# Reordering one step of a software pipeline on TensorE: attention between two expert layers

## The edit

The transposition of queries and keys runs eight groups ahead in place of seven. In a step, the second pair of `max_scores` is issued before `values` and no longer after it. `xn` runs twenty steps ahead in place of eighteen, so the pipeline begins at step -20, and `normalise(1)` moves from step -7 to step -6. Each use of bank 7 waits for the use before it.

```diff
@@ -29,8 +29,8 @@
 R_QK = 8
 R_V = 5
 MAX_LEAD = 6
-QKT_LEAD = 7
-FIRST = -18
+QKT_LEAD = 8
+FIRST = -20
 
 def program(nc, x, wqkvT, wpT, g_rms, wrT, br, w1T, b1, w2T, b2,
             ident, before, ones, expert_rank, tile_start, rope_cos, rope_sin, out):
@@ -527,8 +527,7 @@
                 heads = slice(GH * g, GH * (g + 1))
                 if g == 0:
                     pe.wait_ge(hl_ready, b + 1)
-                before7 = [k for k, v in use7.items() if v == use7["qkT", m] - 1]
-                if before7 and before7[0][0] != "qkT":
+                if use7["qkT", m] > 1:
                     pe.wait_ge(emptied7, use7["qkT", m] - 1)
                 for qk in range(2):
                     for tt in range(SEQ_TILES):
@@ -555,8 +554,7 @@
 
             def max_transpose(b):
                 pe.wait_ge(smax_ready, 2 * N_GRP * (b + 1))
-                if not group(N_GRP * b - 2 + MAX_LEAD):
-                    pe.wait_ge(emptied7, use7["nmaxT", b] - 1)
+                pe.wait_ge(emptied7, use7["nmaxT", b] - 1)
                 for tt in range(SEQ_TILES):
                     last = nc.tensor.transpose(PS[:, 7, tt * P:(tt + 1) * P], Smax[:, b % 2, tt, :], I[:])
                 last.then_inc(filled7, 1)
@@ -592,6 +590,7 @@
 
             def y_transpose(b):
                 pe.wait_ge(emptied6, use6["yu", 2 * b + 1])
+                pe.wait_ge(emptied7, use7["yb", b] - 1)
                 for tt in range(SEQ_TILES):
                     for p in range(2):
                         at = (2 * tt + p) * P
@@ -600,8 +599,9 @@
 
             def turn(n):
                 b, c = seq(n, -7), seq(n, 17)
+                if use7["turn", n] > 1:
+                    pe.wait_ge(emptied7, use7["turn", n] - 1)
                 if b >= 0:
-                    pe.wait_ge(emptied7, use7["yb", b])
                     for tt in range(SEQ_TILES):
                         last = nc.tensor.transpose(PS[:, 7, tt * P:(tt + 1) * P], Yn[:, tt, :], I[:])
                 if c >= 0:
@@ -611,7 +611,7 @@
                 last.then_inc(filled7, 1)
 
             def project(b):
-                pe.wait_ge(emptied7, use7["turn", N_GRP * b + 7])
+                pe.wait_ge(emptied7, use7["proj", b] - 1)
                 for tt in range(SEQ_TILES):
                     last = nc.tensor.matmul(PS[:, 7, tt * P:(tt + 1) * P], YnT[:, tt * P:(tt + 1) * P], Wp[:],
                                             start=True, stop=True)
@@ -623,8 +623,6 @@
                     scores(n)
                 if group(n + MAX_LEAD):
                     max_scores(n + MAX_LEAD, 0)
-                elif n % N_GRP != 3 and ("yb", seq(n, -5)) in use7:
-                    pe.wait_ge(emptied7, use7["yb", seq(n, -5)] - 1)
                 if seq(n, -5) >= 0:
                     y_transpose(seq(n, -5))
                 if seq(n, 2) >= 0:
@@ -633,12 +631,12 @@
                     project(seq(n, -8))
                 if ("turn", n) in use7:
                     turn(n)
-                if group(n - 1):
-                    values(n - 1)
                 if group(n + QKT_LEAD) and not group(n - 1):
                     qk_transpose(n + QKT_LEAD)
                 if group(n + MAX_LEAD):
                     max_scores(n + MAX_LEAD, 1)
+                if group(n - 1):
+                    values(n - 1)
                 if group(n + QKT_LEAD) and group(n - 1):
                     qk_transpose(n + QKT_LEAD)
                 if seq(n, 16) >= 0:
@@ -1081,15 +1079,17 @@
                     residual(seq(n, -8))
                 if group(n + MAX_LEAD):
                     maxima(n + MAX_LEAD, 1)
-                if seq(n, 18) >= 0:
-                    xn(seq(n, 18))
+                if seq(n, 20) >= 0:
+                    xn(seq(n, 20))
                 if n == -13:
                     reload(1, 4)
                     layernorm(2)
                 if seq(n, 13) >= 0:
                     sums(seq(n, 13))
-                if seq(n, 11) >= 0:
+                if seq(n, 11) >= 0 and n != -7:
                     normalise(seq(n, 11))
+                if n == -6:
+                    normalise(1)
                 if n in (1, 3, 5, 7):
                     reload(4 + n // 2, 5 + n // 2)
                 if n == 9:
```

## The computation

```python
x = x + 0.5 * ffn(layernorm(x), ...)     # x: 16 sequences x 256 tokens x 128
x = x + attn(layernorm(x), ...)          # 16 heads of 8
x = x + 0.5 * ffn(layernorm(x), ...)

def attn(x, wq, wk, wv, wproj, g_rms):
    q, k, v = (heads of x @ wq.T, x @ wk.T, x @ wv.T)
    q, k = rope(rms(q)), rope(rms(k))
    scores = einsum('bhtd,bhsd->bhts', q, k) * hd ** -0.5 + 1.0
    y = einsum('bhts,bhsd->bhtd', softmax(scores, -1), v)
    return y.transpose(0, 2, 1, 3).reshape(B, T, C) @ wproj.T

def ffn(x, Wr, br, W1, b1, W2, b2):      # 8 experts, 128 -> 512 -> 128
    e = argmax(x @ Wr.T + br)            # one expert per token
    return relu(x @ W1[e].T + b1[e]) @ W2[e].T + b2[e]
```

## Where the time went without the edit

| | |
|---|---|
| time, median of 3 (lowest to highest) | 662.95 us (660.92 to 663.55) |
| the profiled execution's own time, its span | 659.18 us, 657.4 us |
| busy over the span: PE, DVE, ACT, POOL | 75%, 57%, 48%, 46% |
| 300 to 360 us (attention): PE, DVE, ACT, POOL busy of 60 us | 56.97, 50.75, 50.01, 30.69 us |
| 190 to 240 us (attention fills up): PE, DVE, ACT, POOL busy of 50 us | 36.84, 30.12, 17.62, 29.43 us |
| granted clock of TensorE, 190 to 240 us; 300 to 360 us | 0.50; 1.00 |

### One profiled run, no edit

How to read it: one execution, slowest core, us unless ns; L and a number is a source line. 1 busy time by engine, 2 the same in 40 slices (tenths; PEclk the granted TensorE clock), 3 DMA queues, 4 the chain that set the end, 5 groups by cost and what they waited for, 6 DMA issues and landing times.

```text
span 657.4 us, 13391 instructions
## 1 busy us (share of the span) xinstructions
PE 495.3 (75%) x4185; PEld 370.5 (56%) x4185; DVE 373.8 (57%) x872; ACT 317.7 (48%) x728; POOL 299.7 (46%) x363
## 2 busy tenths in 40 slices
PE   7618676686726799989999999998893287578765
PEld 6517666586713455545555555555573276577764
DVE  5463333343345667888888888887516543333333
ACT  2812222222213257778888888877777222122221
POOL 5024655655429534545555555540000346666553
PEclk9999888988855558999999999999996588888788
DMA  8734344443240000000000000000004544444431
GB/s 268 246 126 126 121 131 128 127 150 107 63 128 0 1 2 2 2 3 3 2 3 2 2 3 2 3 2 3 4 1 160 176 137 125 128 132 137 135 101 41
DMA packets 36981, 49.88 MB, mean 76 GB/s; under 512 B 6256, under 2 KB 23578, under 8 KB 36786
## 3 DMA queue, kind: packets, MB, share of 16 engines
q1 hardware_dynamic: 30674, 36.43, 18.2%
q0 software_dynamic: 6240, 12.61, 6.3%
HBM read 37.99 MB, written 13.50 MB: 78 GB/s over the span
## 4 chain that ended last, share of the span: by engine, by line
PE 59%; DVE 15%; issue 13%; another core or an unknown queue 5%; ACT 4%; POOL 2%; DMA 1%; DVEq 0%; POOLq 0%; SPq 0%; ACTq 0%
PE PS L469 15%; PE PS L482 9%; PE PS L588 9%; PE PS L551 7%; DVE Smax L1053 6%; PE PS L536 3%; PE PS L430 3%; PE PS L521 2%; DVE XX L1023 2%; PE PS L423 2%; PE PS L459 1%; PE PS L573 1%; PE PS L598 1%; PE PS L616 1%
## 5 line engine op out<-in xcount | busy, mean ns | idle before, releaser
L1053 DVE TENSOR_REDUCE Smax<-PS 128x4 f32<-128x1024 f32 x128 | 156.3, 1223 | 47.6 <-PE PS L551 45.5
L469 PE MATMUL PS<-XsT,Ws 128*128 128x128 f32 x624 | 104.4, 319 | 68.9 <-ACT XsT L667 43.2
L339 POOL DMA_INDIRECT Xs<-rows,TokI x78 | 80.1, 1027 | 133.9 <-DVE TokI L942 109.1
L714 ACT ACTIVATE HsT<-PS,Bs 128x128 f32<-128x128 f32 x156 | 48.8, 364 | 186.2 <-PE PS L469 97.8
L469 PEld LDWEIGHTS PS<-XsT,Ws 128*128 128x128 f32 x624 | 89.9, 222 | 78.8 <-ACT XsT L667 48.6
L742 ACT ACTIVATE Pt<-PS 128x1024 f32<-128x1024 f32 x128 | 128.3, 1033 | 2.3 <-PE PS L573 2.1
L965 DVE TENSOR_SCALAR HsT<-PS,Bs 128x128 f32<-128x128 f32 x156 | 47.5, 346 | 90.3 <-PE PS L469 41.5
L482 PE MATMUL PS<-W,HsT 128*128 x624 | 92.1, 296 | 0.4 <-issue 0.2
L482 PEld LDWEIGHTS PS<-W,HsT 128*128 128x128 f32 x624 | 86.1, 214 | 1.0 <-issue 1.0
L551 PE MATMUL PS<-QkT 24*128 24x256 f32 x512 | 67.4, 341 | 17.7 <-DVE Smax L1053 13.8
L551 PEld LDWEIGHTS PS<-QkT 24*128 24x128 f32 x512 | 42.7, 200 | 55.6 <-issue 25.1
(11 more groups left out here) (119 smaller groups left out, 643.0 us busy)
## 6 DMA issues: line engine op xcount, KB each, us to landing
Ws<-w1T SPq DMA_DIRECT2D x78, 256.0 KB
rows<-XX SPq DMA_DIRECT2D x16, 512.0 KB, 3.0
XX<-x SPq DMA_DIRECT2D x8, 256.0 KB, 4.5
W<-w2T SPq DMA_DIRECT2D x1, 2048.0 KB, 7.9
XX<-mid SPq DMA_DIRECT2D x8, 256.0 KB, 4.7
Xs<-rows,TokI POOLq DMA_INDIRECT x78
QkT<-NmaxT SPq DMA_DIRECT2D x64, 4.0 KB
mid<-Ys,TokI POOLq DMA_INDIRECT x39
```

What stands on the lines that cost most here:

```text
L339: pool.indirect_dma_start(Xs[:, u, :], None, rows, bass.IndirectOffsetOnAxis(ap=TokI[:, t:t + 1], axis=0), bounds_check=N_TILES * P - 1, o ...
L469: last = nc.tensor.matmul(PS[:, 2 + 2 * (n % 2) + c // 2, (c % 2) * P:(c % 2 + 1) * P], Ws[:, n % R_WS, c * P:(c + 1) * P], XsT[:, n % 2, ...
L714: last = nc.scalar.activation(HsT[:, n % 2, c, :], PS[:, 2 + 2 * (n % 2), c * P:(c + 1) * P], ACT.Relu, bias=Bs[:, n % 2, c:c + 1])
L1053: nc.vector.tensor_reduce(Smax[:, b % 2, :, at:at + 33:32].rearrange("p t h -> p h t"), PS[:, max_bank(m, pair):max_bank(m, pair) + 2, :]. ...
```

## Forecast, written ahead of the run

Attention was taken as bound by TensorE, busy 56.97 of 60 us. Eleven rounds losing 1.0 us each (11 us), last rounds about even, less 1 to 2 us won in the fill, gave about +10 us: 673 us, range 663 to 682.

## Measured

Run time went up by 0.86%.

The changed kernel takes 668.39 us (median of 21, 661.97 to 674.27) against 662.33 us (median of 21, 657.32 to 667.53) before: a ratio of 1.0086, 95% interval 1.0060 to 1.0112, or 4.0 to 7.4 us of 662.33. The ratio leaves out the few executions that were over 1.5% above the fastest of their kernel, so it is not the ratio of the two medians. The profiled execution took 666.24 us with a span of 664.4 us, against 659.18 and 657.4 us.

The account below looks back on a forecast made before the run.

Parts of the forecast that it names:

- Slower, by this mechanism: Attention in full flow: the second pair of first-pass scores waits for its step's first exponential; slower by over 0.5%, chance 0.75.
- The sum per round: Four steps of a round: waits for the exponential of 0.8, 0.1 and 0.4 us, less 0.3 us gained: 1.0 us.
- the fourth step: Last step of a round: TensorE no longer waits for VectorE, 0.4 us a time before; a gain of 0.3 us.
- The rounds that count: Eleven rounds of attention have projections; each loses 1.0 us, 11 us in all.
- The last rounds even: Last rounds of attention, without projection copies: come out about even.
- The fill: While the pipeline fills, the first maxima no longer stand behind normalise(1): about 1 to 2 us won.
- Net: Whole kernel: about +10 us, 673 us, range 663 to 682.
- The rows: Earlier normalised rows save up to 0.36 us a time, but in a step that then waits for the exponential anyway.

## Review

### Why the prediction was right, and where its parts were off

**The main cause.** The kernel became slower because TensorE now waits for ScalarE in every step. The second pair of first-pass scores writes the banks that the first exponential of the same step reads. Before, 1.0 us of value matmuls (the product of the exponentials with the values) stood between; now nothing does, and TensorE waited there 45 times for 20.2 us in 200 us. Some waits for VectorE went in exchange. In all TensorE idled 7.0 of 60 us in place of 3.0, and a round of four steps became 1.08 us longer, 16.98 us against 15.90. With that order alone put into the kernel before, the round took 17.13 us against 15.90 and the time was 1.3% (0.5 to 2.1%) longer; with the order alone taken out of the changed kernel, the round took 15.57 us and the time was 1.3% (0.4 to 2.2%) shorter than before. The section on PSUM bank collisions in the page PSUM — Partial Sum Buffer of the Trainium skill has the rule behind this dependency: TensorE's writes and another engine's reads of one bank are to be kept apart by a semaphore per bank (and quarter of the partitions), not per address. The traces agree as far as they reach: the pair started 0.04 us behind the exponential's end, and no run here lets the two overlap.

**Slower, by this mechanism.** The forecast was slower with a chance of 0.75: TensorE was busy 57 of 60 us, so an order that makes it wait for the exponential lengthens the round at once. That held.

**The sum per round.** For the four steps of a round 0.8 + 0.1 + 0.4 - 0.3 = 1.0 us was forecast and 1.08 us was measured, but the terms were not right one by one: +0.51, +0.30, +0.33 and -0.06. One wait had been left out. The values now end just before the transposition and the projection, which reuses the bank of the values' product, so the projection stands until ScalarE has copied that product (11 waits of up to 0.2 us, all in the second step; in the fourth the weight load of the projection stands as long, 10 times, but the trace names no releaser). That adds about 0.2 us to each of the two steps that end with a projection (the second and the fourth) and takes about as much off the first, in which ScalarE then gets ahead: the exponential starts 0.84 us after the scores where it started 1.08 us after them before. The waits for VectorE's maxima did go, as forecast for the fourth step (0.7 us in 200 us, against 6.8), but the projection's wait took their gain. That the round came out so near the forecast is luck in part: two errors met.

**The rounds that count.** A loss of 1.0 us in each of eleven rounds was forecast. Each kernel was profiled twice. In the eight rounds from step 12 to step 44 the two pairs of traces show 8.7 us (135.9 against 127.2) and 7.0 us (135.8 against 128.7, where the kernel before began them at a low clock). In the twelve steps before, in which other things also set the pace (TensorE at 1.2 GHz for part of them), the loss was 2.5 us in one pair and 1.0 us in the other, not 3. This is a term that was sized too large.

**The last rounds even.** They took 70.0 us in both kernels. This held.

**The fill.** While the pipeline fills, 1 to 2 us were to be won because the first maxima no longer stand behind `normalise(1)`; 2.5 and 2.7 us were measured. The first scores, `normalise` and the first maxima of the kernel before (L551, L1044, L1053), then the first scores and maxima of the changed kernel:

```profile
205.84 0.80 PE L551 MATMUL PS<-QkT 24*128 24x256 f32 x4 [0.69 <-ACT QkT L667]
...
208.38 1.13 DVE L1044 TENSOR_TENSOR Rn<-Rot,Rr 128x512 f32<-128x512 f32 x1 [5.10 <-POOL Rot L385]
...
209.43 2.34 DVE L1053 TENSOR_REDUCE Smax<-PS 128x4 f32<-128x1024 f32 x2
```

```profile
203.63 0.50 PE L550 MATMUL PS<-QkT 24*128 24x256 f32 x4
...
204.17 2.58 DVE L1051 TENSOR_REDUCE Smax<-PS 128x4 f32<-128x1024 f32 x2 [2.64 <-PE PS L550]
```

In the kernel before, VectorE stood in `normalise` until GpSimd's rope was done, and the first maxima started 2.8 us after their scores were there; in the changed kernel, 0.04 us after. That is the reason named, and the whole gain was sized too small. The first scores themselves were ready 0.9 us later in the changed kernel (1.2 us in the second pair of traces), counted from the first normalised rows, which was left out. With the values put back in front, 1.6 us of the gain stayed; with the new order alone put into the kernel before, there was none. So about 1.0 us of it needs the order together with the rest, and no run shows why or separates the move of `normalise(1)` from the leads.

**Net.** +10 us was forecast; attention grew by 9.1 and 5.8 us in two pairs of traces, and the timed difference is 5.7 us (4.0 to 7.4). So direction and mechanism were right and the size was too large: by the term of the early rounds, by the fill, and by 2 to 3 us outside attention that no run here explains, for the expert stages together were 2.1 and 3.3 us shorter in the two traces of the changed kernel. The other way, 0.5 us were lost between the last scores and the end of attention, 10.0 us against 9.5 in both pairs; this was not forecast and its cause is open.

**The rows.** The forecast gave no net worth to the earlier normalised rows, since their step waits for the exponential anyway. In the changed kernel that held: the step with the rows took 3.93 us, and 3.92 us with the new order alone, where the rows were not moved. Once the exponential is covered, the rest of the change does count: with the values in front again the round took 15.57 us against 15.90. Most of the gain lies in the third and the fourth step (0.13 and 0.19 us), where TensorE waited for the rows before (3.6 us in 200 us, then not at all) and for VectorE's maxima (6.8 us, then 4.8). That points to the rows; no run separates them from the longer lead of the transpositions.

### What to carry to other kernels

When two blocks of an engine's work trade places, look at what ends during the block that moves away: a block of 1 us can be the cover of a wait that costs nothing while the cover is there, and that the profile then shows at most as an idle weight load. Work out the earliest start from the releasing engine's own queue (here the copies that ScalarE makes ahead of its exponential), step by step through a whole round, and include the buffers that the delayed block hands on. And undo the parts of a change one by one: this one held a gain of 1.3% (0.4 to 2.2%) under a loss of more than that.

### What the runs showed of the hardware that was not expected

**Normalised rows slow down beside GpSimd.** The same two instructions of VectorE took 1.14 us before and 0.60 us in the changed kernel. Timeline of before and then of the changed kernel:

```profile
364.90 1.42 POOL L402 TENSOR_TENSOR HL<-Rn,HL 128x256 fp32r<-128x256 f32 x2
...
365.26 1.14 DVE L1023 TENSOR_SCALAR XX<-XX,Mean,Rstd 128x128 f32<-128x128 f32 x2
```

```profile
374.69 0.60 DVE L1021 TENSOR_SCALAR XX<-XX,Mean,Rstd 128x128 f32<-128x128 f32 x2
...
376.43 0.73 POOL L375 TENSOR_TENSOR Rot<-QkRaw,RopeA 128x256 f32<-128x256 f32 x1 [6.29 <-ACT Vg L665]
```

Before, they fell on GpSimd's split of q and k, which was running at 365.26; two steps earlier in the round GpSimd is idle (6.29 us before 376.43). The median of one was 0.46 and 0.46 us in the two traces of before, 0.43 us with the order alone, and 0.34 us in all four traces with the rows twenty steps ahead. In all seven traces a pair of these instructions took 0.59 or 0.60 us whenever GpSimd was idle beside it, and 0.79 to 1.79 us whenever it was not. The section Who interferes with whom in the page SBUF — State Buffer of the Trainium skill has a `tensor_scalar` in a two-port mode and a GpSimd instruction exclude each other, the later one waiting until the other ends. The rows agree in kind, since the slow ones are those beside GpSimd; no run here shows the port or the mode.

**Cutting a run of matmuls costs.** Sixteen value matmuls took 1.00 us from start to next start, two runs of eight with other matmuls between them 1.14 us (the first-pass scores in between not counted). What costs the 0.14 us is not shown.

**The clock of the first rounds differs from one execution to the next.** With the same code the stretch from 280 to 290 us of the kernel before ran at a granted clock of 1.00 in one execution and 0.56 in another, a mean of its two levels, 1.2 and 2.4 GHz. What went before differs too. In the four of seven traces with a clock of 0.56 to 0.83 in this stretch, TensorE had stood still for 1.26 to 2.25 us just before it fell. In the three that kept 1.00 it stood still for 1.08 us there in one and for less than 0.9 us in the others. What TensorE waited for there, the traces do not name.
